# Doubled matmul widths in the relative-position tables, moved splits and logits around two routers, a swapped job order and shared value loads in a four-layer hybrid

## The edit

`relative` works on all 8 images at once: 128 matmuls of 128 columns instead of 256 of 64; ScalarE writes the table products once (float32) and makes the bf16 part from that copy in rows of 1024, instead of reading PSUM twice; image 0's parts are loaded when the seventh of eight stores has landed. `normalise` makes router logits with the 8 router columns as weights and 256 tokens moving, and turns them back by transposes; in `n4` the transposes and logits take the raw rows, and the mean and the scale are put on the logits afterwards. In `n6` the router's bias load and the splits of `x` and of the shared expert's weights move from `route` (ScalarE, GpSimd) into `normalise` (ScalarE, VectorE). In L0 the projection and the attention take the row job before the column job, and SyncE issues the first stack loads after the four stores of a step instead of one by one between them. In the `rows` attention ScalarE issues 8 of 16 value loads, one to an exponential, and SyncE the other 8 at the end of its step.

```diff
@@ normalise @@
             def _(pe):
                 def logits(b):
                     pe.wait_ge(evacuated, b + 1)
+                    if b >= 2:
+                        pe.wait_ge(lt_ready, b - 1)
+                    matmuls(pe, lt_bank(b), lambda k: WG[:, k, :], lambda k: RT[:, k, b * SEQ:(b + 1) * SEQ],
+                            KD).then_inc(logits_done, 1)
+
+                def turn_logits(b):
+                    pe.wait_ge(lt_ready, b + 1)
                     for t in (2 * b, 2 * b + 1):
-                        last = matmuls(pe, ps[:, 4, t * ROUTED:(t + 1) * ROUTED], lambda k: RT[:, k, t * P:(t + 1) * P],
-                                       lambda k: WG[:, k, :], KD)
-                    last.then_inc(logits_done, 1)
...
+                        last = pe.transpose(ps[:, 4, t * ROUTED:(t + 1) * ROUTED], LT[:, t * P:(t + 1) * P],
+                                            ident[0:ROUTED, 0:ROUTED])
+                    last.then_inc(logits_turned, 1)
...
-                    if not gn:
+                    if not (gn or raw):
                         pe.wait_ge(normed, 2 * b + 2)
...
                 def evacuate():
                     for b in range(IMAGES):
                         act.wait_ge(transposed, b + 1)
-                        act.activation(RT[:, :, b * SEQ:(b + 1) * SEQ], pair(b), ACT.Copy).then_inc(evacuated, 1)
...
+                        tokens = slice(b * SEQ, (b + 1) * SEQ)
+                        if halves is not None:
+                            act.activation(halves[:, 0, :, tokens], pair(b), ACT.Copy).then_inc(halved, 1)
+                        act.activation(RT[:, :, tokens], pair(b), ACT.Copy).then_inc(evacuated, 1)
+                        if wg is not None and b:
+                            copy_logits(b - 1)
+                        if b == IMAGES // 2:
+                            split_weights()
+                            if raw:
+                                root()
...
+                if halves is not None:
+                    for b in range(IMAGES):
...
+                        dve.tensor_tensor(halves[:, 1, :, tokens], RT[:, :, tokens], halves[:, 0, :, tokens],
+                                          ALU.subtract).then_inc(w_lo, 1)
+                for i, (raw_w, split) in enumerate(splits):
+                    dve.wait_ge(w_hi, i + 1)
+                    dve.tensor_tensor(split[:, 1], raw_w[:], split[:, 0], ALU.subtract).then_inc(w_lo, 1)
+                if raw:
...
+                    dve.wait_ge(logits_turned, IMAGES)
+                    link(dve.tensor_tensor(CM[:], made, CM[:], ALU.subtract))
+                    dve.tensor_tensor(made, CM[:], RS[:].unsqueeze(2).to_broadcast(each), ALU.mult).then_inc(normed, 1)
@@ project @@
-                        first = 4 * (n - 2) + u
-                        if linear is not None and 0 <= first < linear.RING * len(PAIRS):
-                            b, i = divmod(first, len(PAIRS))
+                    if linear is not None and n >= 2:
+                        for pair in range(4 * (n - 2), min(4 * (n - 1), linear.RING * len(PAIRS))):
+                            b, i = divmod(pair, len(PAIRS))
                             for j in range(2):
                                 linear.load(sp, jobs[0][3 + j], b, b, j, i)
...
-                    if n + 2 < TURNED:
+                    if turned_step(n + 2):
                         turn_block(n + 2)
@@ attend @@
+                def load_half_v(i):
+                    hold(S["v_copied"], index(i, 4, 4))
+                    hold(S["v_loaded"], index(i, 256, 512))
+                    stacks.load_v(sp, scr_v, i + 2, range(HEADS // 2, HEADS))
...
                     if ahead:
                         place_max(i + 1, 0)
+                    if rows and stacks:
+                        load_half_v(i)
...
-                            stacks.load_v(act, scr_v, i + 2, range(2 * (u - 8), 2 * (u - 8) + 2))
+                            stacks.load_v(act, scr_v, i + 2, range(u - 8, u - 7))
@@ relative @@
+                for i, s in enumerate(spilled):
+                    sp.wait_ge(s, 16 * (2 if i < SLOTS - 1 else 1))
+                for i in range(6):
+                    stacks.load_rel(sp, scr_r, 0, i)
+                sp.wait_ge(spilled[SLOTS - 1], 32)
...
+                for u, (axis, t) in enumerate(UNITS):
                     pe.wait_ge(tables.placed[axis], 16 * 8)
...
+                    for g in range(4):
+                        if u >= 2:
+                            pe.wait_ge(ready, 4 * (u - 2) + g + 1)
+                        for i in range(4):
+                            q = 4 * g + i
+                            last = pe.matmul(bank(u, g)[:, i], T[:, axis, q, :], queries(t, axis, q), start=True, stop=True)
                         last.then_inc(done, 1)
...
-                        act.activation(in_order(F[:, c % SLOTS, :], c, g), bank(c, g), ACT.Copy, scale=4.0).then_inc(ready, 1)
-                        act.activation(in_order(PT[:, c % SLOTS, 0, :], c, g), bank(c, g), ACT.Copy,
-                                       scale=4.0).then_inc(part1, 1)
+                def first_parts(u):
+                    for c in (2 * u, 2 * u + 1):
+                        act.wait_ge(ready, 4 * u + 4)
+                        if c >= SLOTS:
+                            act.wait_ge(spilled[c % SLOTS], 16 * (c // SLOTS))
+                        act.activation(PT[:, c % SLOTS, 0], rel_half(c), ACT.Copy).then_inc(part1, 1)
...
+                for u, (axis, t) in enumerate(UNITS):
+                    if u >= 2:
+                        act.wait_ge(rest1, 2 * (u - 1))
+                    for g in range(4):
+                        act.wait_ge(done, 4 * u + g + 1)
+                        act.activation(in_order(u, axis, g), bank(u, g), ACT.Copy, scale=4.0).then_inc(ready, 1)
+                    first_parts(u)
@@ route @@
-                    act.activation(G["x_split"][:, 0], RT[:], ACT.Copy).then_inc(x_hi, 1)
...
-                    dve.wait_ge(loaded, 16)
...
-                    pool.tensor_tensor(G["w_split"][:, 0, 1], G["w_raw"][:], G["w_split"][:, 0, 0], ALU.subtract).then_inc(w_lo, 1)
-                    pool.wait_ge(x_hi, 1)
-                    pool.tensor_tensor(XS[:, 1], RT[:], XS[:, 0], ALU.subtract).then_inc(x_lo, 1)
@@ program @@
-            project(nc, G, "p0", [(W0, True, G["v0"], scr["q0"], scr["k0"]), (W1, False, G["U"], scr["q1"], scr["k1"])],
+            project(nc, G, "p0", [(W1, False, G["U"], scr["q1"], scr["k1"]), (W0, True, G["v0"], scr["q0"], scr["k0"])],
...
+                normalise(nc, rows, "n4", "layer", wg=A["L2_ffn_Wg"], raw=True)
...
+                          [(G["w_raw"], G["w_split"][:, 0])], stats_there=True, wg=A["L3_ffn_Wg"], halves=G["x_split"])
```

More of the change, by code:

```diff
@@ L106, in inverse_root, with normalise @@
     link(dve.tensor_tensor(r, r, t, ALU.mult))
-def normalise(nc, G, name, norm, loads=(), splits=(), rests=True, stats_there=False, wg=None, eps=1e-5):
+def normalise(nc, G, name, norm, loads=(), splits=(), stats_there=False, wg=None, raw=False, halves=None, eps=1e-5):
     X, U, RT, ident, ps = G["X"], G["U"], G["RT"], G["ident"], G["psum"]
@@ L131, in normalise @@
         w_loaded, w_hi, w_lo = ph.sem("w_loaded"), ph.sem("w_hi"), ph.sem("w_lo")
-        WG = ph.sbuf("wg", [P, KD, ROUTED]) if wg is not None else None
         if wg is not None:
-            wg_loaded, logits_done = ph.sem("wg_loaded"), ph.sem("logits_done")
-        src = X if gn else U
+            WG = ph.sbuf("wg", [P, KD, ROUTED])
+            LT = ph.sbuf("logits_t", [ROUTED, TOKENS])
+            wg_loaded, logits_done, lt_ready, logits_turned, halved = (
+                ph.sem(s) for s in ("wg_loaded", "logits_done", "lt_ready", "logits_turned", "halved"))
+            lt_bank = lambda b: ps[0:ROUTED, 5 + b % 2, 0:SEQ]
+        if raw:
+            ONES = ph.sbuf("ones", [P, P])
+            CM = ph.sbuf("centre", [P, TILES, ROUTED])
+            SW = ph.sbuf("wg_sum", [P, ROUTED])
+            ones_there, summed = ph.sem("ones_there"), ph.sem("summed")
+        src = X if gn or raw else U
         mean = (lambda t: ME[:, 0, t:t + 1]) if gn else (lambda t: MV[:, t, 0:1])
@@ L150, in _ @@
                     sp.wait_ge(w_loaded, 16 * len(loads))
-                if wg is not None:
-                    sp.wait_ge(logits_done, IMAGES)
             @block.gpsimd
             def _(pool):
-                for i, (raw, halves) in enumerate(splits if rests else ()):
-                    pool.wait_ge(w_hi, i + 1)
-                    pool.tensor_tensor(halves[:, 1], raw[:], halves[:, 0], ALU.subtract).then_inc(w_lo, 1)
+                if raw:
+                    pool.memset(ONES[:], 1.0).then_inc(ones_there, 1)
             @block.tensor
@@ L182, in _ @@
                     last.then_inc(transposed, 1)
+                    if wg is not None:
+                        if b == 1:
+                            pe.wait_ge(wg_loaded, 16)
```

(77 more changed lines are left out.)

66 lines of the change are left out of this document (24 added, 42 removed).

## What the kernel has to compute

```python
x = x + L0(gn(x))   # linear attention twice: along columns with w_qkv0/w_out0, along rows with w_qkv1/w_out1
x = x + L1(gn(x))   # softmax attention over 256 positions of an image, with relative terms:
#   rel_h = jnp.einsum('bhwc,hkc->bhwk', rq, Rh); rel_w = jnp.einsum('bhwc,wkc->bhwk', rq, Rw)
#   attn = attn + rel_h[..., :, None] + rel_w[..., None, :]
t = to_tokens(x)
t = t + L2_attn(ln(t))   # softmax attention with biases, + its own layer norm with gamma, beta
# L2_ffn: 8 experts, the best one by logits
logits = jnp.einsum('btd,ed->bte', x, Wg); selected = jnp.argmax(logits, axis=-1)
h = silu(x @ gate_bank[e]) * (x @ up_bank[e]); y = h @ down_bank[e]   # e = selected
t = t + y                                                            # x here is ln(t)
t = t + L3_attn(ln(t))
# L3_ffn: a shared expert and the 4 best of 8
gate = jnp.einsum('bsd,ed->bse', x, Wg) + routing_bias
_, top_idx = jax.lax.top_k(gate, 4); weights = softmax(gate over top_idx)
out = swiglu(x, Ws1, Ws2, Ws3) + sum over e of weights[e] * swiglu(x, W1[e], W2[e], W3[e])
t = t + out
```

## Baseline

| | |
|---|---|
| time, median of 3 runs | 1988.12 us (1985.87 to 1990.55) |
| the profiled execution | 1991.96 us, span 1990.0 us |
| mean granted TensorE clock | 0.865 of full |
| PE / PEld busy | 1583.8 us (80%) / 1256.0 us (63%) |
| DVE / ACT / POOL busy | 1238.6 / 799.4 / 790.9 us (62% / 40% / 40%) |
| DMA | 274.03 MB, mean 138 GB/s |

### One profiled run, no edit

The page is one execution under the profiler, slowest core; times in us unless marked ns, Lnnn a source line. Parts: engine busy times, 40 slices in busy tenths (PEclk is TensorE's granted clock), DMA queues, the critical chain, the costliest instruction groups (busy, mean ns, idle before and its releaser), DMA issues. The chain is left out here.

```text
span 1990.0 us, 39157 instructions
## 1 busy us (share of the span) xinstructions
PE 1583.8 (80%) x13340; PEld 1256.0 (63%) x13340; DVE 1238.6 (62%) x2421; ACT 799.4 (40%) x1613; POOL 790.9 (40%) x962
## 2 busy tenths in 40 slices
PE   4958867889998588854594799639987999999990
PEld 2536645857765255534353366438877999999990
DVE  4657756266646766744126888455664777777776
ACT  2311112634543143431122266422115777777770
POOL 1332113240002600130431510037885878787870
PEclk8979978589998688875797799759998999999995
DMA  2558915354304733239313632104116666666645
GB/s 92 175 181 213 197 27 158 127 137 117 107 1 135 173 79 74 45 105 301 95 49 95 183 100 78 41 2 146 65 65 223 230 221 221 228 217 233 211 150 211
DMA packets 286766, 274.03 MB, mean 138 GB/s; under 512 B 59034, under 2 KB 263677, under 8 KB 280959
## 3 DMA queue, kind: packets, MB, share of 16 engines
q1 hardware_dynamic: 214839, 222.00, 36.0%
q10 hardware_dynamic: 63072, 28.66, 5.8%
q0 software_dynamic: 8688, 21.16, 2.9%
HBM read 194.74 MB, written 79.35 MB: 138 GB/s over the span
## 5 line engine op out<-in xcount | busy, mean ns | idle before, releaser
L831 DVE TENSOR_REDUCE a_maxima<-psum 128x2 f32<-128x512 f32 x384 | 256.9, 686 | 129.2 <-PE psum L611 69.6
L89 PE MATMUL psum<-e_x_split,e_up_split 128*128 128x256 f32 x2340 | 311.9, 283 | 7.5 <-DVE e_x_split L1824 7.5
L796 ACT ACTIVATE a_probs<-psum 128x512 f32<-128x512 f32 x384 | 224.8, 598 | 230.4 <-PE psum L633 138.6
L89 PEld LDWEIGHTS psum<-e_x_split,e_up_split 128*128 128x128 f32 x2340 | 292.9, 189 | 7.9 <-DVE e_x_split L1824 7.9
L1868 POOL TENSOR_TENSOR e_up_split<-e_up_raw,e_up_split 128x512 fp32r<-128x512 f32 x195 | 252.8, 1297 | 90.0 <-ACT e_up_split L1790 88.2
L1760 PE MATMUL psum<-e_down_split,e_hidden_split 128*128 128x256 f32 x1170 | 173.5, 284 | 0.4 <-DVE e_hidden_split L1850 0.4
L1760 PEld LDWEIGHTS psum<-e_down_split,e_hidden_split 128*128 128x128 f32 x1170 | 152.4, 188 | 0.6 <-DVE e_hidden_split L1850 0.6
L1845 DVE TENSOR_TENSOR psum<-psum,e_silu 128x256 f32<-128x256 f32 x195 | 83.7, 429 | 106.8 <-ACT e_silu L1811 106.7
L1829 DVE TENSOR_TENSOR e_down_split<-e_down_raw,e_down_split 128x256 fp32r<-128x256 f32 x195 | 146.6, 752 | 0.0
L611 PE MATMUL psum<-s_k_stack,s_q_stack 96*128 96x256 bf16 x512 | 120.6, 291 | 29.3 <-DVEq L814 22.5
L1790 ACT ACTIVATE e_up_split<-e_up_raw 128x512 fp32r<-128x512 f32 x195 | 121.4, 624 | 20.7 <-DMA e_up_raw<-in_w_ffn 20.7
(11 more groups left out here) (245 smaller groups left out, 3243.5 us busy)
## 6 DMA issues: line engine op xcount, KB each, us to landing
e_up_raw<-in_w_ffn SPq DMA_DIRECT2D x39, 1280.0 KB, 7.4
e_down_raw<-in_w_ffn SPq DMA_DIRECT2D x39, 640.0 KB, 4.2
s_q_stack<-scr_q SPq DMA_DIRECT2D x192, 128.0 KB, 3.2
s_k_stack<-scr_k SPq DMA_DIRECT2D x140, 128.0 KB, 3.1
scr_q<-p_parts SPq DMA_DIRECT2D x40, 384.0 KB, 2.7
scr_k<-p_parts SPq DMA_DIRECT2D x40, 384.0 KB, 3.1
scr_x<-empty_row ACTq DMA_DIRECT2D x1, 10140.0 KB, 47.1
e_x_pack<-scr_x SPq DMA_DIRECT2D x39, 260.0 KB, 4.8
```

The source lines that it names most:

```text
L89: last = eng.matmul(out, lhs(a, k), rhs(b, k), start=i == 0, stop=i == len(terms) - 1)
L796: act.activation(PB[:, u % PR], st_bank(u), ACT.Exp, scale=0.25).then_inc(S["probs"], 1)
L831: dve.tensor_reduce(MX[:, u // 8, :, u % 8], s_bank(u), AX.X, ALU.max).then_inc(S["s_used"], 1)
```

## Measured

New time over old: 0.964, so faster.

The changed kernel takes 1918.60 us (median of 3, 1911.39 to 1921.66) against 1988.12 us; the ratio is 0.964 (95% interval 0.960 to 0.969), a gain of 69.5 us. Measured a second time, later, it took 1914.52 us against 1988.48 us, ratio 0.963 (0.960 to 0.966). The profiled execution took 1911.39 us, the fastest of its three, and the profiled one before was slower than its median (1991.96 us), so the two spans lie further apart (80.4 us) than the medians do.

What follows compares the result with a forecast made beforehand. No single engine bounds the whole: phases stand in a row with full stops, so savings add. 28 + 17 + 9 + 6 + 1 = 61 us, 1988 to 1927 us, range 1912 to 1944.

Steps and rivals of the forecast that it cites:

- That savings of phases add: Whole program: phases stand in a row with full stops between, so each phase's saving adds; sum 61 us.
- `relative`, forecast 28 us: `relative`: weight loads set the matmul pace, so 128 double-width matmuls need about 27 us instead of 54.8; gain 28 us.
- by some microseconds: `relative`: work after the matmuls (ScalarE, GpSimd, VectorE, store, reload) grows by some microseconds, but the old phase had a tail.
- The second router, forecast 16 us: `g6`: without GpSimd's splits beside VectorE's bias addition and comparison, and without the 2.2 us bias wait, 16 us go.
- The second normalise, forecast about even: `n6`: cheaper logits gain what the moved splits cost VectorE; 17 us given for it and `g6` together.
- The first normalise, forecast 9 us: `n4`: transposes on raw rows start 7 us earlier, logits are cheaper, corrections cost one microsecond; gain 9 us.
- The first projection, forecast 6 us: L0's projection: loads batched behind stores shorten VectorE's 22 us key-store wait, turning the columns moves into late steps; gain 6 us.
- The rows attention, forecast 1 us: Rows attention: ScalarE waits mostly for TensorE's scores, so fewer issues there bring about 1 us.
- The way to the other side: Whole kernel: strongest case for no gain, three effects together giving about 1995 us; slower was given 0.02.
- strided reads: `relative`, slower case: strided reads of 128 columns halve the pace of the widened matmuls; no separate size or chance.
- splits that pile up: `n6`, slower case: the splits pile up on ScalarE and VectorE; no separate size or chance.
- SyncE's loads delaying the maxima: Rows attention, slower case: SyncE's extra loads delay the maxima by 5 us an image; no separate chance.

Runs made afterwards that it cites:

- the version that has the other edits too: Changed kernel plus VectorE making `relative`'s first remainder, `n4` router weights loaded a phase earlier, `n6` weights' remainder made earlier: 1903.63 us, ratio 0.957; again 1902.29 us, 0.958.

## Review

### Why the prediction was right, and where its terms were wrong

The forecast was 1927 us within 1912 to 1944 us, faster by 61 us; measured were 1918.6 us, 69.5 us less. The main cause is that six phases of a program with full stops between them were each shortened, and the largest part is `relative`: from 67.5 to 45.0 us, because half as many matmuls of twice the width replace those that filled it. After it come the second router (35.9 to 19.3 us), the rows attention (212.6 to 194.0 us in the profiles, usually about 14 us), the first projection (108.8 to 94.5 us) and the two normalises with router logits (4.6 and 3.9 us).

- **That savings of phases add.** Right: the differences of eight phases sum to 80.2 us, and the two profiled spans differ by 80.4 us; no phase outside these eight moved by more than 0.8 us.
- **`relative`, forecast 28 us, measured 22.5.** The claim was that the number of matmuls sets the pace, through the weight loads, so that doubled matmuls keep it. The pace held: at a clock of 0.50 a record of 64 columns takes 0.20 us and one of 128 columns 0.22 us. That it is the weight load behind this fits (TensorE's weight loads were busy 54.7 of those 54.8 us), but no run singles it out. With the matmuls cut back to 64 columns and all else of the change in place, the phase took 72.5 us. The size was off in the step that let the tail grow "by some microseconds" against a tail that was there anyway. The matmuls end 31.6 us sooner (54.8 to 23.2 us; a clock that rose to 1.00 behind the first 4 us, which the forecast did not count on, gave some of it), but what follows them grew by about 9 us. About half of that is GpSimd's subtraction and VectorE's, which hold each other up (VectorE's takes 3.0 us beside GpSimd's and 1.2 alone): with GpSimd's made by VectorE, the phase fell from 45.0 to 40.2 us. The rest of the growth was not taken apart.
- **The second router, forecast 16 us, measured 16.6.** The step named GpSimd's splits as what stretched two VectorE passes. Right: with one GpSimd pass of 8.3 us put back there, a VectorE addition took 8.07 instead of 0.29 us and the router 27.2 instead of 19.3 us.
- **The second normalise, forecast about even, measured 3.9.** The step weighed cheaper logits against the moved splits. It left out that ScalarE had stood 6.5 us waiting for the shared expert's weights, and had split them for 3.4 us, before it copied the first transposes out, so that TensorE was idle for 6.4 us; the change puts this split behind the fifth image. In the trace TensorE's wait is cut to 2.15 us; no run tests it alone. The weights' remainder (4.15 us on VectorE) then ended the phase: with it made before the last images', the phase took 25.4 to 26.0 instead of 27.9 us.
- **The first normalise, forecast 9 us, measured 4.6.** The step "on raw rows they start 7 us earlier" held for the transposes alone, which started 9 us earlier. The logits behind them waited 4.1 us for the router's weights, whose DMA started with the phase. On normalised rows, and so with the later start, the phase took 26.9 us against 24.5 to 26.6 us in seven profiles on raw rows, so most of the gain, 30.4 to 26.9 us, comes without them, from the cheaper logits. With the weights loaded one phase ahead (in the version that has the other edits too) it took 19.9 and 20.8 us.
- **The first projection, forecast 6 us, measured 14.3.** The mechanism was right, the term sized at less than half: VectorE's waits for the stores fell from 32.6 us (22.1 and 10.5) to 6.3 us. The forecast took off part of it for turning the columns in the late steps; that cost nothing. Stores ahead of loads alone brought the whole (94.5 us), the new job order alone nothing (108.8 us, total ratio 1.001).
- **The rows attention, forecast 1 us, measured 18.6 (usually about 14).** This was the wrong step. It took "ScalarE waits mostly for TensorE's scores" as a sign that ScalarE's issues were free. That wait is a sum over the phase, and where the issues stand it is the other way round: the scores were complete 0.4 to 1.6 us before the exponential that reads them began, and two issues of 0.85 us stood in its way, while TensorE waited for the PSUM bank that ScalarE had yet to empty. With all sixteen loads on ScalarE again the attention took 209.9 us (208.4 to 212.5 us in four profiles of such kernels, 193.9 to 199.4 us in nine with the loads split); the split alone in the kernel before made that kernel 13.6 us faster. Of the 19 us in the profile, 5.6 are TensorE's idle time and 13.3 are the same matmuls at a higher granted clock (0.91 for 0.83). Why the clock was higher is not settled: it was 0.83 to 0.87 in the four profiles with sixteen loads on ScalarE and 0.88 to 0.91 in the nine with eight, but 0.83 with none on ScalarE and all on SyncE, where TensorE stood idle most.
- **The way to the other side.** It named strided reads, splits that pile up and SyncE's loads delaying the maxima. The first did not happen. Of the second little did: ScalarE's split held TensorE 2.15 us and VectorE's ended the phase, which was shorter all the same. The third is real, though not at this share: with all sixteen loads on SyncE the attention took 220.9 us, worse than before the change, with TensorE waiting 22.2 us for the maxima's rows.

The terms missed low by 12 us or more (attention), 8 us (projection) and 3 us (second normalise) and high by 5.5 and 4.4 us (`relative`, first normalise), so the total was nearer than its parts. That it came out in the range is in part luck: had `relative` and the first normalise saved what was forecast, 9.9 us more, the time would have been 1908.7 us, below 1912.

### What to carry to other kernels

An engine that "waits for" its producer in a sum over a phase may be what holds the producer in one part of it: compare there when its input was complete with when it started (here 0.4 to 1.6 us apart) before calling the engine's DMA issues free. Share issues so that no queue holds an urgent transfer behind patient ones. Put stores that free a buffer ahead of loads that only fill one. When one engine of a chain is relieved, cost the next link by its durations while its neighbours run, above all float32 passes of VectorE and GpSimd over SBUF; load small operands one phase before the first matmul that wants them; and do not put a wait for a late load ahead of copies that another engine needs.

### What the runs showed of the hardware that was not expected

- A VectorE addition of 128x128 float32 values, 0.29 us alone, took 8.07 us beside a GpSimd pass of 8.27 us, as long as that pass lasted; in the old router the passes beside GpSimd's took 5.9 and 9.7 us. In these rows the work is not slowed in proportion but held until the other is done.
- TensorE was recorded busy 10.00 of 10 us with matmuls of 64 columns and its granted clock stayed at 0.50 (1.2 GHz) over all their 54.8 us; with 128 columns in the same place it was at 1.00 (2.4 GHz) from 330 to 345 us, about 4 us after the matmuls began. The Trainium skill, "TensorE: Matmul & The Clock Gate", section "What's actually happening", says that activity releases the throttle; here the engine's busy share alone did not tell when.
- A small load of router weights, issued while large transfers kept the DMA engines at a share of about 1.0, landed 6 us later (842.3 to 848.3 us); TensorE lost 4.1 us to it. The same kind of load in the second expert layer's normalise of the kernel before landed after 1.6 us.
- Two consecutive issues by ScalarE took 0.85 us, a single one 0.33 us, and an exponential whose scores were complete did not start until they were over.
